# State sums that alternate between two PSUM banks, and up products that share one, in a fused state space and mixture-of-experts kernel

## The edit

The state sum of group g is kept in bank 5 or 2 by the parity of g, so `start_sum(g)` waits for the `finish_y` of group g-2 instead of g-1. Bank 2 was the second bank of the ups; all ups of the first three groups now go to bank 6, and each waits for the gelu of the one before it. The last group's five ups have five banks. The tasks have new places on all engines, in the loop, in the setup and behind the last scan. The arithmetic is the same. The diff, with the places behind the last scan (`ffn_last`), the setup's on VectorE and GpSimd, and the first part of ScalarE's `ffn_last` left out:

```diff
@@ -149,8 +149,9 @@
         bank = [ctx.enter_context(nc.psum_tensor(f"bank{i}", [P, 512], F32)) for i in range(8)]
         p_du = bank[0]
         p_dbu = [bank[3], bank[1]]
-        p_sum = bank[5]
-        p_up = [bank[6], bank[2]]
+        p_sums = [bank[5], bank[2]]
+        p_sum = p_sums[(G - 1) % 2]
+        p_up = [bank[6], bank[5]]
...
@@ -293,7 +294,7 @@
         sz_out = bank[4]
 
         def up_out(g, p):
-            return p_up[(g * PAIR + p) % 2] if g < G - 1 or p < 2 else (bank[0], bank[3], bank[1])[p - 2]
+            return p_up[0] if g < G - 1 else (bank[6], bank[5], bank[0], bank[3], bank[1])[p]
...
@@ -309,7 +310,7 @@
         def expert_out(e, t):
 
             apart = e == NE - 1 and t == GT - 1
-            return (p_sum, p_up[1], p_up[0], bank[0], bank[3], bank[1])[2 if apart else e % 6][:, t * D:(t + 1) * D]
+            return (p_sum, p_up[0], p_up[1], bank[0], bank[3], bank[1])[2 if apart else e % 6][:, t * D:(t + 1) * D]
...
@@ -322,7 +323,7 @@
         w_blocks = [(w_up[:, c, j:j + 5], w_ups[:, 0, c, j:j + 5], w_ups[:, 1, c, j:j + 5]) for j in (0, 5) for c in range(CH)]
 
         UPS = 2 * CH
-        FFN = 61
+        FFN = 69
...
@@ -502,27 +503,27 @@
                 if r == 7:
                     gating(g, 1)
                     gating(g, 2)
+                if r == 9:
                     gating(g, 3)
-                if r == 9:
                     gating(g, 4)
...
@@ -671,47 +672,49 @@
 
                 if r == 3:
                     norm_scale(g)
+                    xfT_out(g)
+                    nc.scalar.preload_act_table_set("gelu_and_others")
+                    xfT_low(g)
                 if r == 4:
-                    xfT_out(g)
-                    xfT_low(g)
-                    nc.scalar.preload_act_table_set("gelu_and_others")
                     gelu(g, 0)
+                if r == 5:
                     logits_out(g)
-                if r == 6:
                     gelu(g, 1)
                     gelu(g, 2)
+                if r == 7:
                     gatesT_out(g)
                     gelu(g, 3)
                     gelu(g, 4)
...
+                if r == 21:
+                    gatesT_out(g)
+                if r == 50:
                     gelu(g, 4)
             def ahead(k):
 
-                limit = DS * sum(k >= first for first in (0, 8, 13, 14))
+                limit = DS * sum(k >= first for first in (0, 8, 12, 13))
                 if k < STEPS:
                     return min(4 * k + 4, 2 * k + NA, limit)
-                if 4 < k % STEPS <= 7:
-                    k = k // STEPS * STEPS + 4
+                if 3 < k % STEPS <= 7:
+                    k = k // STEPS * STEPS + 3
                 return min(2 * k + NA, limit)
 
             silu_u(0)
@@ -730,26 +733,27 @@
 
                 if k == 1:
                     silus()
+                if k == 2:
                     dt_rows(1)
+                if k == 3:
                     sz_turned(0)
-                if k == 2:
-                    bias_high()
+                if k == 4:
+                    rows_out(1)
                     sz_turned(1)
-                if k == 3:
-                    rows_out(1)
+                    sz_turned(2)
+                if k == 6:
                     softplus(1)
-                    sz_turned(2)
-                if k == 5:
                     dt_rows(2)
-                    rows_out(2)
                     sz_turned(3)
                 if k == 7:
+                    rows_out(2)
                     rows_out(3)
-                if k == 8:
                     dt_rows(3)
                 if k == 9:
+                    bias_high()
+                if k == 10:
                     softplus(2)
-                if k == 12:
+                if k == 11:
                     softplus(3)
             for k in range(N + FFN):
                 for i in range(done, ahead(k)):
@@ -867,7 +871,7 @@
                     dve.wait_ge(s_gTe, g)
                 else:
                     dve.wait_ge(s_delta, 2)
-                nc.vector.tensor_tensor(p_m[:], p_sum[:], sz[:, g, :], ALU.mult).then_inc(s_yf, 1)
+                nc.vector.tensor_tensor(p_m[:], p_sums[g % 2][:], sz[:, g, :], ALU.mult).then_inc(s_yf, 1)
 
             def residual(g):
 
...
@@ -1009,64 +1014,62 @@
                     drive_factor(3)
             def ffn(g, r, at):
 
+                if (r, at) == (0, 1):
+                    finish_y(g)
+                if (r, at) == (0, 2):
+                    residual(g)
                 if (r, at) == (1, 2):
-                    finish_y(g)
-                if (r, at) == (2, 0):
-                    residual(g)
-                if (r, at) == (2, 2):
                     norm(g)
                 if (r, at) == (3, 1):
                     norm_offset(g)
                 if (r, at) == (6, 0):
                     top2(g)
-                if (r, at) == (6, 1):
                     pick(g)
                 if (r, at) == (6, 2):
                     gate(g)
                 if (r, at) == (7, 2):
                     gatesT_low(g)
-                if (r, at) == (10, 2):
                     gating(g, 1)
-                if (r, at) == (13, 0):
+                if (r, at) == (12, 2):
                     gating(g, 2)
+                if (r, at) == (15, 1):
                     gating(g, 3)
-                if (r, at) == (14, 2):
                     gating(g, 4)
-                if (r, at) == (15, 1):
                     total(g)
...
@@ -1180,20 +1183,22 @@
 
             def start_sum(g):
 
-                if g:
-                    pe.wait_ge(s_yf, g)
+                if g >= 2:
+                    pe.wait_ge(s_yf, g - 1)
+                elif g:
+                    pe.wait_ge(s_delta, 1)
                 else:
                     pe.wait_ge(k_skip, 1 + CH)
                 for t in range(GT):
                     for c in range(CH):
-                        nc.tensor.matmul(p_sum[:, t * D + c * P:t * D + (c + 1) * P], u[:, g, c, t * P:(t + 1) * P], skip[:, c],
+                        nc.tensor.matmul(p_sums[g % 2][:, t * D + c * P:t * D + (c + 1) * P], u[:, g, c, t * P:(t + 1) * P], skip[:, c],
                                          start=(t == 0 and c == 0), stop=False, skip_group_check=True)
 
             def sum_n(i):
                 pe.wait_ge(*((s_tail, 1) if i == LAST else (s_hc, i + 1)))
                 for c in range(CH):
                     for t in range(GT):
-                        last = nc.tensor.matmul(p_sum[:, t * D + c * P:t * D + (c + 1) * P],
+                        last = nc.tensor.matmul(p_sums[i // DS % 2][:, t * D + c * P:t * D + (c + 1) * P],
                                                 hc[:, i % NP, c * L + t * P:c * L + (t + 1) * P], ident[:], is_transpose=True,
                                                 start=False, stop=(i % DS == DS - 1), skip_group_check=True)
                 last.then_inc(s_y, 1)
@@ -1252,12 +1257,10 @@
                 if m == 0:
                     pe.wait_ge(e_up, UPS)
                     pe.wait_ge(s_delta, 3)
-                if g == G - 1 and p >= 2:
-                    pe.wait_ge(*((s_dbu, UNITS) if p == 2 else (s_h, UNITS)))
-                elif m >= 2:
-                    pe.wait_ge(s_gelu, m - 1)
-                elif m == 1:
-                    pe.wait_ge(s_delta, 1)
+                if g == G - 1 and p >= 1:
+                    pe.wait_ge(*((s_yf, G - 1) if p == 1 else (s_dbu, UNITS) if p == 2 else (s_h, UNITS)))
+                elif m:
+                    pe.wait_ge(s_gelu, m)
                 for h, j in enumerate(members(p)):
                     for c in range(CH):
                         last = split_matmul(up_out(g, p)[:, h * GW:(h + 1) * GW], [w_ups[:, r, c, j, :] for r in range(2)],
@@ -1318,76 +1321,82 @@
                     up(g, 0)
                 if (r, at) == (5, 0):
                     logits(g)
-                if (r, at) == (5, 2):
+                if (r, at) == (5, 1):
                     transpose_logits(g)
-                if (r, at) == (6, 0):
                     up(g, 1)
+                if (r, at) == (6, 1):
                     up(g, 2)
+                if (r, at) == (6, 2):
+                    transpose_gates(g)
                 if (r, at) == (7, 0):
-                    transpose_gates(g)
                     up(g, 3)
+                if (r, at) == (7, 2):
                     up(g, 4)
-                if (r, at) == (8, 2):
+                if (r, at) == (9, 0):
                     down(g, 0)
                     down(g, 1)
                     down(g, 2)
-                if (r, at) == (9, 0):
+                if (r, at) == (9, 1):
+                    biases(g)
+                if (r, at) == (9, 2):
                     down(g, 3)
-                if (r, at) == (9, 2):
-                    biases(g)
-                if (r, at) == (11, 0):
+                if (r, at) == (10, 2):
                     down(g, 4)
...
```

(153 more changed lines are left out.)

1 line of the change is left out of this document (removed).

## The computation

```python
def step(state, xs):                       # 16 states for each of 256 channels
    d_t, B_t, C_t, u_t = xs
    dA = jnp.exp(d_t[..., None] * A)
    state = state * dA + (d_t * u_t)[..., None] * B_t[:, None, :]
    return (state, jnp.einsum('ben,bn->be', state, C_t))
...
y = y + D[None, :, None] * u
y = y * jax.nn.silu(z)                     # z = layernorm(x)
...
logits = xf @ gate_w                       # xf = layernorm(x + y)
top_logits, top_idx = jax.lax.top_k(logits, 2)
top_gates = jax.nn.softmax(top_logits, axis=-1)
h = gelu(jnp.einsum('nd,edh->neh', xf, w1) + b1)
out_e = jnp.einsum('neh,ehd->ned', h, w2) + b2
routed = jnp.einsum('ne,ned->nd', gates, out_e)
shared = gelu(xf @ shared_w1 + shared_b1) @ shared_w2 + shared_b2
```

## Baseline

| | before |
|---|---|
| time, median of 3 runs | 191.69 us (191.47 to 192.2) |
| profiled execution, its own time | 192.37 us |
| span of its trace | 190.2 us |
| TensorE busy, matmuls | 156.5 us (82%) |
| VectorE busy | 158.8 us (83%) |
| ScalarE busy | 118.8 us (62%) |
| GpSimd busy | 111.8 us (59%) |
| the 64 scans on VectorE | 75.3 us |
| the 64 drive products on VectorE | 40.7 us |
| share of the chain that ended last, TensorE | 15% of the span, none of it before the last scan |

### One profiled run, no edit

How to read it: one execution, slowest core, us unless ns; L and a number is a source line. 1 busy time by engine, 2 the same in 40 slices (tenths; PEclk the granted TensorE clock), 3 DMA queues, 4 the chain that set the end, 5 groups by cost and what they waited for, 6 DMA issues and landing times. The chain is left out here.

```text
span 190.2 us, 3070 instructions
## 1 busy us (share of the span) xinstructions
PE 156.5 (82%) x953; PEld 135.6 (71%) x953; DVE 158.8 (83%) x289; ACT 118.8 (62%) x254; POOL 111.8 (59%) x122
## 2 busy tenths in 40 slices
PE   6979959444990788969999897728999989999993
PEld 6859956323760758959988797616889988889982
DVE  5656999999929999999999999999679998313465
ACT  2364899997139997895999844897027343316410
POOL 2002199989436469786799978619998970104000
PEclk9996996997569555996999999985999999999999
DMA  2794998323930604532836461495335017010001
GB/s 68 224 307 138 212 345 306 116 55 68 305 135 22 190 24 145 189 112 87 274 120 187 133 199 58 97 271 189 124 104 159 3 35 244 0 52 7 0 0 57
DMA packets 19474, 25.48 MB, mean 134 GB/s; under 512 B 2730, under 2 KB 9858, under 8 KB 19458
## 3 DMA queue, kind: packets, MB, share of 16 engines
q1 hardware_dynamic: 18946, 25.13, 43.1%
q10 hardware_dynamic: 512, 0.16, 0.4%
HBM read 24.08 MB, written 1.20 MB: 133 GB/s over the span
## 5 line engine op out<-in xcount | busy, mean ns | idle before, releaser
L336 POOL TENSOR_TENSOR hc<-hst,c_bc 128x512 f32<-128x512 f32 x63 | 79.6, 1287 | 20.8 <-DVE hst L852 18.3
L852 DVE TENSOR_TENSOR_SCAN hst<-decay,bank 128x512 f32<-128x512 f32 x64 | 75.3, 1200 | 3.7 <-issue 3.7
L667 ACT ACTIVATE decay<-delta,aneg 128x255 f32<-128x255 f32 x128 | 52.0, 493 | 3.5 <-DVE delta L821 3.0
L1286 PE MATMUL bank<-w_dn,hid 128*128 128x256 f32 x160 | 38.7, 398 | 4.4 <-POOL hid L494 4.4
L843 DVE TENSOR_TENSOR bank<-bank,b_bc 128x512 f32<-128x512 f32 x64 | 40.7, 679 | 0.1
L1196 PE MATMUL bank<-ident,hc 128*128 128x128 f32 x256 | 38.5, 302 | 1.4 <-POOL hc L336 1.2
L1286 PEld LDWEIGHTS bank<-w_dn,hid 128*128 128x128 f32 x160 | 31.4, 201 | 9.2 <-POOL hid L494 4.8
L1196 PEld LDWEIGHTS bank<-ident,hc 128*128 128x128 f32 x256 | 33.1, 157 | 5.8 <-POOL hc L336 3.0
L1100 PE MATMUL bank<-xfT,w_ups 128*128 128x256 f32 x80 | 24.5, 306 | 1.3 <-ACT hid L637 1.3
L637 ACT ACTIVATE hid<-bank,cols 128x256 f32<-128x256 f32 x40 | 16.5, 471 | 12.7 <-PE bank L1102 12.7
L1102 PE MATMUL bank<-xfT,w_ups 128*128 128x256 f32 x80 | 23.3, 291 | 0.0
(11 more groups left out here) (134 smaller groups left out, 217.9 us busy)
## 6 DMA issues: line engine op xcount, KB each, us to landing
c_bc<-bc_hbm SPq DMA_DIRECT2D x32, 256.0 KB, 3.4
b_bc<-bc_hbm SPq DMA_DIRECT2D x31, 256.0 KB, 4.0
w_up<-gate_hbm SPq DMA_DIRECT2D x12, 256.0 KB, 4.3
x<-in_x_dram SPq DMA_DIRECT2D x2, 512.0 KB, 4.7
w_up<-in_L_ffn_w_dram SPq DMA_DIRECT2D x2, 512.0 KB, 6.1
w_dn<-in_L_ffn_w_dram SPq DMA_DIRECT2D x1, 1024.0 KB, 8.9
out_dram<-x SPq DMA_DIRECT2D x8, 128.0 KB, 2.0
ctx_nat<-in_ctx_dram SPq DMA_DIRECT2D x2, 128.0 KB, 2.3
```

The lines of the kernel that those rows point to most:

```text
L336: return engine.tensor_tensor(chunked(hc[:, i % NP, :]), chunked(hst[:, i % NH, :]), both(c_bc[:, i // 2 % NC, i % 2, :]), ALU.mult)
L667: nc.scalar.activation(decay[:, i % NA, c, 1:L], delta[:, g, c, 1:L], ACT.Exp, scale=aneg[:, c, n:n + 1]).then_inc(s_decay, 1)
L852: nc.vector.tensor_tensor_scan(hst[:, i % NH], decay[:, i % NA].rearrange("p c l -> p (c l)"), p_dbu[i % 2][:], 0.0, ALU.mult, ALU.add).th ...
L1286: last = nc.tensor.matmul(o, hid32[:, p, col:col + P], w_dn[:, j, :], start=(t == 0 and h == 0 and p == 0) or (own and (t == 0 or e == NE ...
```

## On the chip

The edit cost 2.1% of the run time.

The changed kernel takes 196.01 us (median of 4 runs, 194.44 to 196.37) against 191.58 us for the kernel before (191.37 to 192.2, 4 runs): a ratio of 1.021, 95% interval 1.0148 to 1.0273. It is slower, and outside the range that was forecast. A ratio is estimated over the undisturbed runs, with one run of 197.92 us in the experiments left out, and need not equal the ratio of the medians.

The account below looks back on a forecast made before the run. VectorE was taken to bound the kernel up to the last scan, TensorE to work from the last sum to the end. The sum 3 - 1.5 - 0.3 = 1.2 us gained gave 190.4 us, range 186.0 to 194.5.

Parts of the forecast that it names:

- VectorE bounds the kernel up to the last scan: Up to the last scan: 64 scans of 1.2 us and 64 drive products of 0.68 us run almost back to back.
- from there TensorE works to the end: From the last sum, near 158.4 us: TensorE works through downs, ups and downs, all still there after the change; no gain.
- 0.3 us of loss: Behind the last scan: the later gates crowd the mixing, costing 0.3 us.
- Three of the 3.72 us before group 1's first scan come back: At group 1's first scan: moving the second dt projection behind the projections regains about 3 of 3.7 us.
- The gap for group 2's normalisation factor stays: At group 2's normalisation factor, which GpSimd makes late: its work ahead is the same, so the 2.63 us gap is kept.
- An early `finish_y`: At three group boundaries: it comes three scans earlier, VectorE stands where GpSimd or TensorE lags; 0.5 us each, 1.5 in all.
- The serial ups: On TensorE, between sums: ups run one after another and should cost nothing.
- TensorE's wait for `finish_y` held up no scan: On TensorE: the second bank for sums frees it from this wait, which held up no scan; no gain counted.
- The way to the slower side: Serial ups and gelus deliver last sums 2 us late at three boundaries: 194.7 us with 3 gained; slower overall had 0.26.

## Afterwards

### Why the prediction was wrong

The kernel was forecast 1.2 us faster, at 190.4 us (1.2 us off the 191.69 us measured by then is 190.5); it became 4.4 us slower. **The main cause** in the changed kernel is the new order on ScalarE in group 0's feed-forward part. Two states' decays and two table loads (1.28 + 1.71 + 1.28 us) now stand before the first gelu and the copy of the logits, which starts at 82.24 instead of 78.78 us, and VectorE, which sets the pace, stands 2.66 us for them; its stretch from group 1's first scan to group 2's grew from 33.24 to 36.20 us. The new places with the old banks took 195.0 us with the same 2.66 us; with ScalarE's old order put back there, 192.4 us, even with the kernel before. A late copy of the logits alone, in the old kernel, took 195.6 us. The single bank for the ups is a second cause, hidden behind the first: it costs nothing that the changed kernel's trace shows, but alone, with all old places, it took 195.5 us, and with it in place ScalarE's old order gains nothing (196.9 us). Either change is enough for most of the loss, and both must be undone to be rid of it.

Point by point:

- *VectorE bounds the kernel up to the last scan; from there TensorE works to the end.* It held. From the last state's product to the end the span shows 33.16 us before and 33.31 after, where 0.3 us of loss was forecast.
- *Three of the 3.72 us before group 1's first scan come back, as a dt projection that waited for ScalarE moves behind the projections.* This step failed. The gap is 3.21 us, and 0.31 us went to the delta just before it. ScalarE's wait of 6.03 us was seen rightly, but TensorE's idle time in the kernel before (1.99 us) stood before its transposes of the last `sz` (the gate made from `x`) and not before the dt projection, and the new order does not free ScalarE. Group 3's projection also waits for ScalarE's copy of the last transposed `sz`, and ScalarE makes that copy after the dt rows of group 2's projection, which itself now stands behind three states' sums (48.27 to 51.03 us). In the changed kernel they run one after the other: projection at 50.96 us, dt rows at 52.05, `sz` at 52.44, next projection at 53.12, rows at 54.19, decays at 55.37. With the decays moved ahead of those rows, and TensorE's dt projection of group 2 later, the gap fell to 0.42 us and the time to 193.9 us: the gap is this chain.
- *The gap for group 2's normalisation factor stays.* It did: 2.63 us before, 2.34 after.
- *An early `finish_y` (VectorE's reading of a group's sum) costs 0.5 us at each boundary.* In the changed kernel it cost nothing: there is no idle time before any of the first three (57.50, 93.69 and 127.16 us). The term was too large, though the mechanism exists. With group 2's decays two steps later the sum came late and this wait was 4.17 us, and the time 199.0 us.
- *The serial ups (one bank, each up waits for the gelu before it) lie between sums and cost nothing.* This step failed as a mechanism, though the changed kernel's trace shows no loss by it. With the banks changed alone the kernel took 195.5 us: the third up stood 4.60 us for a gelu that lies behind decays and table loads on ScalarE, the gates' transpose stood behind that up, and VectorE stood 4.46 us for the gates. The new places avoid this gap, since group 2's decays come before the gelus, and so make the other.
- *TensorE's wait for `finish_y` held up no scan.* It agrees with the traces: in the kernel before VectorE has no idle time from group 1's first scan to group 2's normalisation factor. No gain is seen from its going: the 6.00 us of idle time before `start_sum(1)` are gone, and TensorE now stands 7.37 us before group 0's token transposes, for ScalarE.
- *The way to the slower side: TensorE, held by the serial ups, brings the last sums 2 us late at three boundaries, 194.7 us.* The sign came; in the changed kernel the mechanism did not, and 194.7 us lay outside the forecast's own range, which ended at 194.5.

The step that decided the outcome is one that the sum does not have: ScalarE's new order in group 0's feed-forward part was put at nothing, without a reason, and no rival went through ScalarE's table loads. It cost a wait of 2.66 us. What was missed is how tight ScalarE is between 75 and 88 us of the kernel before. It had 62% of the span busy, so its moves were not priced; in this stretch VectorE takes the logits 1.4 us after ScalarE's copy ends, and the low half of the gates 0.6 us after (88.40 against 87.77 us).

Not all is accounted for. From the first drive to the last product VectorE took 4.0 us longer (140.76 against 136.75 us). The logits' gap is 2.66 of it; the gaps at group 1's start and at group 2's factor together 0.5 us less; about 0.9 us are `w_ups` casts and normalisation offsets that took longer (below). The remaining 0.9 us is many small pieces. The changed kernel's trace also starts its first drive 0.86 us earlier and ends 0.15 us later behind the last product, which makes the 3.3 us between the two traces; the medians differ by 4.4. The earlier start need not come from the change: two kernels with the same program up to there began that drive at 18.71 and 20.41 us. How much of the changed kernel's excess of about 1 us over the new places with old banks (196.0 against 195.0 us) is real stays open: the two ranges overlap, and from group 1's first scan to group 2's their traces take the same 36.20 us.

### What to carry to other kernels

An engine with spare time in the mean can have none in the stretch where its answer is awaited: before moving its tasks, read its own timeline there, and count the table loads that the new order puts between a wait and its answer, not only how many there are. Two buffers that become one turn an engine's order into a chain: every detour of the reader then also holds up what stands behind the writer. And a repair that shows nothing is not a refuted cause; here the same edit brought nothing with one bank and 2.6 us between the medians (2.0 us in the stretch concerned) with two.

### What the runs showed of the hardware

A switch of ScalarE's table took 1.28 us each time, and where the next activation waited for nothing else it started within 0.02 us of its end (77.20 + 1.28, decays at 78.49 us). The Trainium skill, "ScalarE: Activation LUTs", section "What ACT_TABLE_LOAD costs", has about 1283 ns for the load and about 1380 ns more for a drain. This trace agrees on the first; the second appears neither behind the load nor ahead of it, where the cast before it ended at 77.18 us.

TensorE ran at half clock after a long wait. With the banks changed alone it stood idle for 4.60 us, up to 85.38 us, and the up that followed had a granted clock of 0.50, the level of 1.2 GHz, and took 2.9 us; the up just before the wait had 1.00 and took 1.7 us.

Two small VectorE instructions took longer when a GpSimd product ran beside them. The same cast of 128x640 took 0.47 us in one place of the changed kernel and 1.26 us in another; the product running beside the second ended at 36.78 us and the cast at 37.12. The offset of 128x2 numbers took 0.14 us in group 0 and 1.22 us in group 2, where a GpSimd product had begun at 141.82 us, 0.06 us before it. In VectorE's and GpSimd's timelines of the changed kernel:

```profile
21.84 0.47 DVE L987 CAST w_ups<-w_up 128x640 fp32r<-128x640 f32 x1
...
34.27 2.51 POOL L337 TENSOR_TENSOR hc<-hst,c_bc 128x512 f32<-128x512 f32 x2
...
35.86 1.26 DVE L987 CAST w_ups<-w_up 128x640 fp32r<-128x640 f32 x1
```

The ends are regular: another of these casts, of 0.61 us, ended at 25.14 us and the product beside it at 24.78, 0.36 us earlier, as against 0.34 us here; the long offset ended at 143.10 us, within 0.02 us of its product. The scans did not grow (1200 and 1202 ns in the mean, none over 1.23 us in the two traces). The Trainium skill, "SBUF — State Buffer", section "SBUF: two separate sides", says that some VectorE instructions and GpSimd share a pair of ports under an exclusive lock, held for a whole instruction. The casts that ended after the product did fit that. No run here took the GpSimd product away, so that the lock is the cause was not shown.
